# A graph layer with scattered rows: the clears of the first part in fourteen pieces, and three multiplications moved from POOL to DVE

## What was changed

The first part is cleared in fourteen pieces of 7 blocks at steps 4 to 17; POOL waits for them, and the count is checked, at step 20. The unrolled steps now reach to step 23, and the loop behind them clears 10 blocks of the second part in each of 9 turns (9 blocks in 10 turns before). The last multiplication of groups 1, 3 and 5 runs on DVE.

```diff
-LOOPS = {2: (10, None, 0, ((1, 9),)), 15: (6, 0, 6, ((2, 15),)), ...
+LOOPS = {3: (9, None, 0, ((1, 10),)), 15: (6, 0, 6, ((2, 15),)), ...
...
-    CLEARS = (7,) + ...
+    CLEARS = (14,) + ...
...
-    EARLY = 12
-    CLEAR_AT = 2
+    EARLY = 20
+    CLEAR_AT = 4
+    FIRST_PIECES = 14
+    ON_VECTOR = (1, 3, 5, 6, 7, 8)
...
+        def scaled_before(f, again, vector):
+            kind = [e for e in range(len(FINISH)) if (e in ON_VECTOR) == vector]
+            return len([e for e in kind if e < f]) + again * len(kind)
...
-                    if f > 0:
+                    if f > 0 and f - 1 not in ON_VECTOR:
                         stretch(f - 1)
...
-                if isinstance(s, int) and CLEAR_AT <= s < CLEAR_AT + 7:
-                    clear_first(act, (s - CLEAR_AT) * (NB // 7), NB // 7)
+                if isinstance(s, int) and CLEAR_AT <= s < CLEAR_AT + FIRST_PIECES:
+                    clear_first(act, (s - CLEAR_AT) * (NB // FIRST_PIECES), NB // FIRST_PIECES)
...
-                if f < SHARED - 1:
-                    act.wait_ge(z_scaled, f + (SHARED - 1) * again + 1)
+                if f in ON_VECTOR:
+                    act.wait_ge(y_ready, scaled_before(f, again, True) + 1)
                 else:
-                    act.wait_ge(y_ready, f - SHARED + 1 + (len(FINISH) - SHARED + 1) * again + 1)
+                    act.wait_ge(z_scaled, scaled_before(f, again, False) + 1)
...
-                if f == SHARED - 1:
+                if f < SHARED and f in ON_VECTOR:
                     dve.wait_ge(rstd_ready, m + 1)
                     dve.wait_ge(y_centred, f + SHARED * again + 1)
                     nc.vector.tensor_tensor(result(f)[:, 0:n, :], result(f)[:, 0:n, :], var[...].to_broadcast([P, n, D]), ALU.mult).then_inc(y_ready, 1)
```

More of the change, by code:

```diff
@@ L35 @@
 AT_END = 42
-LOOPS = {2: (10, None, 0, ((1, 9),)), 15: (6, 0, 6, ((2, 15),)), 28: (6, 1, 6, ((3, 14),)), 38: (3, 2, 8, ((4, 28), (5, 28)))}
+LOOPS = {3: (9, None, 0, ((1, 10),)), 15: (6, 0, 6, ((2, 15),)), 28: (6, 1, 6, ((3, 14),)), 38: (3, 2, 8, ((4, 28), (5, 28)))}
 LOOP_AT = (9, 9, 11, 0, 0)
@@ L75, in node_sums_kernel @@
     TAIL = (PARTS - 1) * NU - AT_END
-    CLEARS = (7,) + tuple(next(n for n, _, _, cl in LOOPS.values() if c in dict(cl)) + 1 for c in range(1, PARTS))
+    CLEARS = (14,) + tuple(next(n for n, _, _, cl in LOOPS.values() if c in dict(cl)) + 1 for c in range(1, PARTS))
     SUBS = [(PARTS - 2, b + a, n) for b in range(NB - 2 * AT_END, NB, 7) for a, n in ((0, 4), (4, 3))]
```

## The computation

```python
h = jnp.tanh(edge_attr @ W1 + b1) @ W2 + b2
msg = x[dst] * h
attn = jnp.exp(msg @ linear_coef)
num = segment_sum(msg * attn, src)
den = segment_sum(broadcast(attn), src)
x = layernorm(x + where(den > 0, num / den, num))
```

## Baseline

| | us |
|---|---|
| median of 3 runs | 2118.5 (2117.52 to 2122.37) |
| profiled execution, its own time | 2120.09 |
| its span | 2117.9 |
| POOL busy | 1565.1 (74%), of it L631 1517.1 |
| PE busy | 1817.2 (86%) |
| DVE busy | 1444.5 (68%) |
| ACT busy | 954.9 (45%) |
| chain that ended last, POOL L631 | 47% |
| clears of the first part issued | 7, from 21.7 to 58.3 |
| last scatter issued | 2026.1 |

### One profiled run, no edit

How to read it: one execution, slowest core, us unless ns; L and a number is a source line. 1 busy time by engine, 2 the same in 40 slices (tenths; PEclk the granted TensorE clock), 3 DMA queues, 4 the chain that set the end, 5 groups by cost and what they waited for, 6 DMA issues and landing times.

```text
span 2117.9 us, 52135 instructions
## 1 busy us (share of the span) xinstructions
PE 1817.2 (86%) x15764; PEld 1458.6 (69%) x15764; DVE 1444.5 (68%) x3385; ACT 954.9 (45%) x3767; POOL 1565.1 (74%) x1604
## 2 busy tenths in 40 slices
PE   5887777778889999967789899998889999999794
PEld 3555555545678778845467788785778788888694
DVE  5765555545678777755567678775777788888676
ACT  3654444444444444444444444344444344444335
POOL 3777777777777777777777777777777777777736
PEclk8998888887899999998889999898999999999895
DMA  6443333345446556433244555453566754554452
GB/s 188 126 121 95 92 101 100 95 112 148 132 120 178 152 143 167 126 86 87 83 129 129 158 140 157 132 148 82 150 157 166 177 143 132 148 139 115 113 134 66
DMA packets 317719, 273.44 MB, mean 129 GB/s; under 512 B 134460, under 2 KB 266703, under 8 KB 317563
## 3 DMA queue, kind: packets, MB, share of 16 engines
q1 hardware_dynamic: 250979, 209.08, 38.2%
q0 software_dynamic: 50048, 52.95, 7.8%
q10 hardware_dynamic: 16536, 9.51, 1.9%
HBM read 186.66 MB, written 84.70 MB: 128 GB/s over the span
## 4 chain that ended last, share of the span: by engine, by line
POOL 48%; PE 23%; issue 17%; DMA 4%; DVE 4%; ACT 2%; SPq 1%; POOLq 0%; DVEq 0%; ACTq 0%
POOL scattered_rows L631 47%; PE bank L808 6%; PE bank L742 3%; DMA scattered_rows<-rows,slot 3%; PE bank L759 2%; PE bank L752 2%; PE bank L829 2%; PE bank L725 1%; PE bank L709 1%; PE bank L733 1%; PE bank L740 1%; DVE index_f L1213 1%; PE bank L706 1%; ACT rows L913 1%; PE bank L723 1%
## 5 line engine op out<-in xcount | busy, mean ns | idle before, releaser
L631 POOL DMA_INDIRECT scattered_rows<-rows,slot x1564 | 1517.1, 970 | 507.0 <-issue 461.9
L1174 DVE TENSOR_REDUCE slot<-bank 128x4 uint32<-128x396 f32 x391 | 221.3, 566 | 451.9 <-DMA scattered_rows<-rows,slot 407.9
L808 PEld LDWEIGHTS bank<-back_all,index_f 128*128 128x128 f32 x3388 | 416.3, 197 | 16.6 <-issue 9.5
L808 PE MATMUL bank<-back_all,index_f 128*128 128x65 f32 x3388 | 413.2, 277 | 6.7 <-DVE acc L1223 6.7
L913 ACT ACTIVATE rows<-rows 128x64 f32<-128x64 f32 x1564 | 411.5, 337 | 0.1
L922 ACT COPY xg<-bank 128x256 f32<-128x256 f32 x391 | 145.6, 372 | 534.1 <-PE bank L752 495.0
L930 ACT COPY edT<-bank 128x256 f32<-128x256 f32 x391 | 143.4, 367 | 521.4 <-PE bank L733 515.3
L706 PE MATMUL bank<-hot,drop_own 128*128 128x396 bf16 x391 | 142.2, 364 | 203.6 <-DVE slot L1174 202.8
L742 PE MATMUL bank<-W2d,h 128*128 128x128 f32 x1564 | 307.7, 324 | 0.0
L759 PE MATMUL bank<-edT,W1d 128*128 128x256 f32 x782 | 285.6, 449 | 4.0 <-ACT edT L930 4.0
L742 PEld LDWEIGHTS bank<-W2d,h 128*128 128x128 f32 x1564 | 227.8, 210 | 53.5 <-issue 14.1
(11 more groups left out here) (127 smaller groups left out, 2697.4 us busy)
## 6 DMA issues: line engine op xcount, KB each, us to landing
ed<-in_edge_attr SPq DMA_DIRECT2D x390, 128.0 KB
rel_all<-relative_dst SPq DMA_DIRECT2D x194, 256.0 KB
back_all<-scattered_rows SPq DMA_DIRECT2D x98, 330.0 KB
scattered_rows<-rows,slot POOLq DMA_INDIRECT x1564
back_all<-scattered_rows SPq DMA_DIRECT2D x49, 264.0 KB
win<-in_x SPq DMA_DIRECT2D x391, 32.0 KB
back_all<-scattered_rows SPq DMA_DIRECT2D x49, 198.0 KB
scattered_rows<-zero ACTq DMA_DIRECT2D x7, 866.2 KB, 8.3
```

The costliest lines, as they stand in the source:

```text
L631: nc.gpsimd.indirect_dma_start(out=rows_dram[:, :], out_offset=bass.IndirectOffsetOnAxis(ap=slot[:, v, j:j + 1], axis=0), in_=rows[:, v, j ...
L808: m = pe.matmul(psSums[un.half][:, b * ACC:(b + 1) * ACC], pick0[un.c][:, un.pick, b * CAP[un.c] + k, :], back0[un.c][:, un.v, b, k, 0:ACC ...
L1174: nc.vector.tensor_reduce(slot[:, u, :], psRank[:, 0:J * NBK].rearrange("p (j b) -> p j b", j=J), AX.X, ALU.max).then_inc(slot_ready, 1)
```

## Measured

The kernel now needs 0.53% less time.

| | before | after |
|---|---|---|
| median of 5 runs, us | 2117.52 (2117.40 to 2122.37) | 2107.83 (2106.56 to 2108.22) |
| ratio | | 0.9947 (95% interval 0.9932 to 0.9962) |
| profiled execution, its own time | 2120.09 | 2106.56 |
| its span | 2117.9 | 2103.7 |
| POOL busy | 1565.1 | 1560.1 |

The kernel became faster. The ratio stands for 11.2 us of 2118.5 (8.1 to 14.4); 2118.5 times the ratio is 2107.3. The scatters themselves cost what they did; what changed is the time between them.

A forecast was written before the change was run, and what follows sets the result against it. The prediction took POOL's queue of scatters to set the time: 2118.5 us, minus 8.7 for starving removed near the start, plus 1.5 for multiplications moved to DVE, gives 2111.3 us, range 2107.5 to 2117.5.

The forecast's parts named there:

- POOL's queue of scatters sets the time, and starving near the start reaches the end in full: 1,564 scatters on POOL, one per 1.27 us; three early waits lose 11.7 us, which reach the kernel's end in full.
- The clears cause it: Near the start, seven clears of 866 KB keep the DMA engines busy and make window loads late: 11.7 us lost.
- The clears cause the third wait too: POOL's third early wait, 2.23 us before a scatter, was put down to the clears: 1.9 us of the 11.7.
- Five clears go out within a few steps: Near the start, five of the seven 866 KB clears are issued within a few steps of 3 us.
- I leave 3 us of starving: POOL near the start: 3 us of the 11.7 remain, as traffic stays near what the engines move; gain 8.7 us.
- the smaller pieces and the later start: Fourteen 433 KB pieces, one per step, begin two steps later: PE builds a lead, each load has less in front.
- The loads of the other indices stay and cost: Index loads at steps 5 and 6 stay, keeping traffic near what the engines move; 3 us of starving left.
- The check at step 20 costs nothing: The count's check at step 20 comes later than the last clear and was to cost nothing.
- Moving the multiplications loses 0.75 us for groups 1 and 3 each, nothing for group 5: At the end, DVE's multiplication takes about 1.2 us; the mean slips 1.1, L1302 returns 0.35; loss 1.5 us in all.

The follow-up runs named there:

- clears alone: Changed kernel with the last multiplications of groups 1, 3 and 5 left on POOL; new clears, check and loop kept: 2109.49 us, ratio 0.9958.
- clears from step 2: Changed kernel with the fourteen clear pieces of 433 KB at steps 2 to 15 instead of 4 to 17: 2108.55 us, ratio 0.9958 of the kernel before.
- two per step: Changed kernel with two of the fourteen 433 KB clear pieces in each of steps 4 to 10: 2109.98 us, ratio 0.9958 of the kernel before.

## Looking back

### Why the prediction was right in its direction and too small

- *POOL's queue of scatters sets the time, and starving near the start reaches the end in full.* Right as far as the last scatter. POOL's three extra waits before (9.11, 1.31 and 2.23 us ahead of a scatter; 11.75 us beyond its usual 0.30) are gone after the change, and the last scatter is issued 11.8 us earlier, at 2014.3 instead of 2026.1. Behind it, the stretch to the normalisation varied by 4.7 us between runs, so that a single profile does not show the rest of the way; the ratio of the times, 11.2 us (8.1 to 14.4), agrees with it.
- *The clears cause it.* Right for 10.0 of the 11.75 us, and this is the main cause of the gain. With the old clears put back and all else as changed, POOL starved by 10.0 us and the kernel took 2117.72 us, 0.9991 of the kernel before; with the new clears, the later check and loop, and the multiplications left on POOL, it starved by nothing and took 2109.49 us (0.9958).
- *The clears cause the third wait too.* Wrong, for 1.9 us of the sum. The last clear had been issued at 58.3 us, and POOL's wait ended at 84.9. In the trace before, PE stood idle for 4.25 us until DVE had the count at step 12, and POOL's wait followed. With the old clears, the count at step 20 and the later loop, this wait was not there. So, as the trace has it, the later check, to which the prediction gave no gain, brought one; the loop was moved together with it.
- *Five clears go out within a few steps.* Wrong in the count: four do, at 21.7, 24.9, 27.9 and 30.9 us. The fifth went out at 49.0, because ACT was itself held up.
- *I leave 3 us of starving.* This is the term that was mis-sized: 0 was left. I took DMA engines that stay busy for a sign that POOL would still wait. They did stay busy (265 GB/s from 30 to 40 us), but what POOL waits for is one late load, and its reserve of finished rows covers shorter ones. With two pieces of 433 KB in each step from step 4 the DMA share was 0.94 to 0.98 from 30 to 60 us, the longest wait for a window 4.6 us, and POOL starved by nothing; before, one such wait was 15.9 us. I gave two reasons for the gain, the smaller pieces and the later start, as if they added up. Each is enough alone, with the later check in both runs: the same bytes per step two steps later, in pieces of 433 KB, left 0 (2109.98 us), and half the bytes per step from the old step left 0 (2108.55 us).
- *The loads of the other indices stay and cost.* They cost before, not after. The trace before shows SP's list of them, with the loads among them, taking 15.5 us from its first issue to its end, many single issues 2 us; with the new clears it takes 5.3. How much of the 10 us is this list's and how much the clears' own stays open: moved ahead of the old clears it took 4.0 us and POOL starved by 7.0, but 4.7 of them followed a window load that now stood behind the list. The other 2.3 followed window loads that had only the clears beside them.
- *The check at step 20 costs nothing.* Right: no wait of POOL longer than its usual one stands there.
- *Moving the multiplications loses 0.75 us for groups 1 and 3 each, nothing for group 5.* The mechanism was right, the size too large: 0.47 us each (distances of 8.35 us instead of 7.88 between the groups that follow), 0.02 for group 5. DVE's multiplication of group 1 began at 2058.63, POOL's addition ended at 2059.41, and the multiplication ended 0.95 us behind that; I had twice the time of seven blocks, 1.2 us, and 1.09 is what it takes alone. The mean behind it began 0.87 us after the addition's end instead of 0.03, and L1302 (L1309 after) gave 0.35 back, as forecast. The Trainium skill, "SBUF — State Buffer", section "SBUF: two separate sides", says that a DVE operation with two inputs in SBUF and a GpSimd operation that reads SBUF lock each other out for a whole instruction; the 1.73 us beside the addition and 1.09 alone agree with it. With this move alone the kernel took 2118.94 us, 1.0008 of before (0.9996 to 1.0019).

With both terms as measured, 11.75 us of gain for 8.7 and 0.96 us of loss for 1.5, the sum is 10.8 us of gain instead of 7.2. The measured ratio stands for 11.2 (8.1 to 14.4), the medians differ by 9.7. The forecast 2111.3 us was 3.5 us above the median, and 2107.3, the ratio times the old time, is just under the low end of the range, 2107.5.

### What to carry to other kernels

Bulk traffic without a deadline hurts where one wanted load falls behind it, and by the longest single wait, not by the share of busy DMA engines: look for the longest wait for a load, and compare it with the reserve of the engine that sets the time. Here a wait of 6.1 us for window loads cost POOL nothing (half the bytes per step from the old step), and one of 7.7 us cost it 4.7 us (index loads moved ahead of the old clears). Either a later start, when a burst of other issues is over, or half the bytes per step removed the loss that the clears made; both were run with pieces of 433 KB and the later check only. And an operation taken from POOL's list is worth nothing when POOL was waiting for DVE anyway (0.60 us ahead of each group); given to DVE beside a POOL operation, it cost 0.47 us.

### What the runs showed that I had not expected

- Issuing a DMA from SP took 0.24 to 0.45 us in most cases and often 1.3 to 2.7 us while large clears were under way. In a list of issues this time adds up on the issuing queue: 15.5 us against 5.3.
- The stretch from the last scatter to the normalisation varies by 4.7 us between kernels with the same code there: 24.8 (multiplications alone), 25.2 (changed kernel), 26.6 (before), 27.1 (index loads ahead of the old clears), 29.0 (clears alone), 29.2 (clears from step 2), 29.4 (old clears put back) and 29.6 us (two per step). The end does not hang on the last scatters there: PE starts on the rows of the fifth part at 1990.3 us in the changed kernel and at 1994.4 with the clears alone, and from this start to POOL's first operation of the normalisation it is 48.9 to 50.0 us in all eight profiles. In the run with the clears alone, the chain of waits leaves POOL at 1887 us, and the windows show PE's granted clock at 0.57 from 1900 to 1920:

```profile
1900.00:1920.00 20.00, 18.96 (x101) 15.35 (x101) 10.33 (x25) 5.12 (x19) 15.40 (x16) 0.57 0.38 101
```

  In the changed kernel it is this:

```profile
1900.00:1920.00 20.00, 19.17 (x161) 16.14 (x162) 14.80 (x36) 7.25 (x28) 15.37 (x16) 0.91 0.49 136
```

  Most of those 20 us ran near the lower of the clock's two levels (1.2 of 2.4 GHz) in the one and near the upper in the other, and 101 matmuls were done instead of 161. PE had been busy for 18.91 of the 20 us ahead of it, at full clock. It had been busy for 18.95 of them, at full clock, in the changed kernel too. That the lower clock made the 4 us is argued from the two traces, not tested, and a third speaks against it as the whole cause: with the multiplications alone, PE did 134 matmuls at 0.79 in the same 20 us, and the stretch was the shortest. Single runs of the clears alone ranged from 2105.1 to 2111.0 us, so the time varies by more than these 4 us within one kernel too.
- The stretch from the last DVE instruction to the end was 3.7 or 3.8 us in five of the changed programs, 4.7 with the clears alone, 5.7 before and 7.0 with the multiplications alone, with the same stores in all. Why was not followed up.
- On one chip the kernel before took 2125.62 us instead of 2117.5. The run taken there shows a median of 971 ns for a scatter, 967 in all others. 4 ns times 1,564 scatters is 6.3 us of the 8.1, which fits a time set by POOL's queue; it is one chip.
